# Taking 21 readerless products of ones out of TensorE's order

## The diff under test

The 21 entries `warm:0` to `warm:20` leave PE_TABLE. No other entry changes its bank or its place relative to the rest; the table is only wrapped anew, and the function `warm` stays without a caller. Of the lines of the diff, rewrapped ones aside, these are what changes:

```diff
-warm:0@2 turn:pro0@3 kv:0@5 qT:0@4 raw:0@7 warm:1@5 raw:1@3 kvT:0@0 v:0@5
+turn:pro0@3 kv:0@5 qT:0@4 raw:0@7 raw:1@3 kvT:0@0 v:0@5
...
-rwkv_out:1@1 values:77 values:78 values:79 out:15@4 warm:2@6
-heads:3@5 warm:3@6 warm:4@1 warm:5@6 project:3@7 warm:6@5 warm:7@6 warm:8@4 warm:9@6 warm:10@4 warm:11@7 ffn_bias:2:1@1 ffn_bias:3:1@0 warm:12@3
-warm:13@4 turn:ffn2_1@2 turn:ffn1_2@4 turn:ffn1_3@2 hidden:2:1:0@4 hidden:3:1:0@5
+rwkv_out:1@1 values:77 values:78 values:79 out:15@4
+heads:3@5 project:3@7 ffn_bias:2:1@1 ffn_bias:3:1@0
+turn:ffn2_1@2 turn:ffn1_2@4 turn:ffn1_3@2 hidden:2:1:0@4 hidden:3:1:0@5
...
-ffn_out:2:1 ffn_out:3:1 ffn_bias:1:2@5 warm:14@1 turn:rwkv_2@1 rk:2@3 turn:rwkv_3@7 warm:15@1 rv:2@2 rk:3@3 warm:16@0
-rv:3@2 rr:3@3 rr:2@2
+ffn_out:2:1 ffn_out:3:1 ffn_bias:1:2@5 turn:rwkv_2@1 rk:2@3 turn:rwkv_3@7 rv:2@2 rk:3@3
+rv:3@2 rr:3@3 rr:2@2
...
-ffn_out:2:2 ffn_out:3:2 warm:17@0 warm:18@5 warm:19@4 warm:20@1
+ffn_out:2:2 ffn_out:3:2
```

More of the change, by code:

```diff
@@ L93 @@
 PE_TABLE = """
[L94 to L133, removed]
@@ L134 @@
-step:145@0 step:146@6 step:147@5 step:148@1 step:149@7 step:150@4 step:151@3 step:152@0 values:72@2 values:73 rr:1@5 step:153@6 step:154@4 step:155@3
-step:156@1 step:157@0 out:14@7 values:74 values:75 values:76 step:158@4 step:159@3 rwkv_out:1@1 values:77 values:78 values:79 out:15@4 warm:2@6
-heads:3@5 warm:3@6 warm:4@1 warm:5@6 project:3@7 warm:6@5 warm:7@6 warm:8@4 warm:9@6 warm:10@4 warm:11@7 ffn_bias:2:1@1 ffn_bias:3:1@0 warm:12@3
-warm:13@4 turn:ffn2_1@2 turn:ffn1_2@4 turn:ffn1_3@2 hidden:2:1:0@4 hidden:3:1:0@5 hidden:2:1:1@2 hidden:3:1:1@3 hidden:2:1:2@7 hidden:3:1:2@6
@@ L138 @@
-hidden:2:1:3@4 hidden:3:1:3@2 ffn_out:2:1 ffn_out:3:1 ffn_bias:1:2@5 warm:14@1 turn:rwkv_2@1 rk:2@3 turn:rwkv_3@7 warm:15@1 rv:2@2 rk:3@3 warm:16@0
-rv:3@2 rr:3@3 rr:2@2 hidden:1:2:0@2 hidden:1:2:1@4 rwkv_out:2@3 hidden:1:2:2@0 hidden:1:2:3@7 rwkv_out:3@2 ffn_out:1:2 ffn_bias:2:2@7 turn:ffn2_2@2
-turn:ffn2_3@0 ffn_bias:3:2@6 hidden:2:2:0@4 hidden:3:2:0@5 hidden:2:2:1@0 hidden:3:2:1@1 hidden:2:2:2@3 hidden:3:2:2@2 hidden:2:2:3@4 hidden:3:2:3@5
-ffn_out:2:2 ffn_out:3:2 warm:17@0 warm:18@5 warm:19@4 warm:20@1
+turn:pro0@3 kv:0@5 qT:0@4 raw:0@7 raw:1@3 kvT:0@0 v:0@5 raw:2@1 raw:3@4 turn:pro1@7 content:0:1@0 content:0:0@6 restack:0:0@2 restack:0:1@7
@@ new lines @@
+restack:0:2@3 restack:0:3@0 raw:8@2 raw:4@1 kv:1@5 restack:1:0@6 restack:1:1@0 restack:1:2@7 restack:1:3@2 restack:2:0@4 restack:2:1@0 restack:2:2@6
+raw:5@4 raw:9@3 restack:2:3@7 restack:3:0@6 restack:3:1@5 restack:3:2@2 piece:0@1 restack:3:3@7 raw:6@4 piece:1@6 piece:2@3 kvT:1@5 piece:3@1 qT:1@6
+piece:4@3 raw:10@1 piece:5@6 piece:6@3 piece:7@0 v:1@5 piece:8@3 piece:9@1 piece:10@5 restack:4:0@2 restack:4:1@4 piece:11@6 piece:12@3 maximum:0@1
+restack:4:2@5 restack:4:3@0 restack:5:0@1 raw:7@2 piece:13@6 raw:11@1 piece:14@5 piece:15@0 restack:5:1@4 restack:5:2@6 piece:16@5 restack:5:3@7
@@ new lines @@
+maximum:1@3 restack:6:0@4 piece:17@5 restack:6:1@3 restack:6:2@6 step:0@5 piece:18@1 raw:12@3 piece:19@7 piece:20@4 piece:21@1 restack:6:3@6
+piece:22@2 step:1@0 piece:23@5 step:2@2 step:3@7 restack:7:0@4 restack:7:1@5 restack:7:2@1 maximum:2@2 piece:24@4 restack:7:3@0 raw:13@6 piece:25@2
+piece:26@3 step:4@1 step:5@0 piece:27@5 piece:28@4 values:0@7 values:1 step:6@2 piece:29@3 piece:30@5 piece:31@4 content:1:1@7 out:0@6 piece:32@3
+piece:33@5 piece:34@4 step:7@1 step:8@0 piece:35@2 piece:36@6 piece:37@3 step:9@5 values:2@4 values:3 piece:38@2 piece:39@0 raw:14@6 maximum:3@2
@@ new lines @@
+step:10@5 piece:40@4 maximum:4@0 step:11@1 piece:41@2 raw:15@5 piece:42@1 content:1:0@0 piece:43@2 step:12@3 piece:44@4 step:13@1 piece:45@6 out:1@2
+step:14@3 step:15@4 piece:46@5 piece:47@1 values:4@6 values:5 values:6@5 maximum:5@4 step:16@1 step:17@6 step:18@7 out:2@3 step:19@4 piece:48@1
+step:20@2 step:21@6 piece:49@3 piece:50@7 values:7 values:8@4 values:9 piece:51@5 piece:52@3 piece:53@0 step:22@6 piece:54@1 step:23@7 step:24@2
+step:25@6 piece:55@3 step:26@5 step:27@7 out:3@2 step:28@0 piece:56@6 values:10 values:11 maximum:6@2 piece:57@5 piece:58@3 piece:59@6 step:29@1
@@ new lines @@
+step:30@7 piece:60@2 piece:61@0 values:12@4 values:13 heads:0@5 step:31@7 piece:62@2 out:4@3 piece:63@0 values:14 values:15 maximum:7@2 step:32@1
+step:33@6 out:5@0 step:34@3 step:35@4 step:36@1 step:37@5 piece:64@0 step:38@6 step:39@7 piece:65@2 piece:66@3 project:0@4 piece:67@0 piece:68@2
+piece:69@5 piece:70@1 piece:71@3 piece:72@6 values:16@0 values:17 values:18 step:40@5 piece:73@2 piece:74@3 step:41@7 step:42@1 piece:75@6 piece:76@4
+piece:77@2 step:43@5 step:44@3 piece:78@6 step:45@7 piece:79@1 step:46@4 step:47@5 values:19 values:20@3 maximum:8@1 piece:80@6 out:6@0 piece:81@2
@@ new lines @@
+piece:82@7 piece:83@4 piece:84@1 values:21 values:22 values:23 piece:85@6 out:7@4 piece:86@5 piece:87@6 piece:88@1 heads:1@0 step:48@4 step:49@5
+step:50@3 step:51@2 project:1@0 step:52@7 step:53@5 piece:89@3 piece:90@4 step:54@1 step:55@6 piece:91@7 piece:92@2 piece:93@3 step:56@5 piece:94@4
+values:24@1 values:25 values:26 step:57@6 piece:95@5 piece:96@2 step:58@7 step:59@6 maximum:9@3 values:27 values:28 values:29 abs_sum@2 piece:97@7
+piece:98@1 turn:ffn1_0@6 piece:99@0 piece:100@4 piece:101@2 piece:102@1 piece:103@7 piece:104@6 step:60@0 step:61@3 step:62@4 step:63@5 step:64@1
@@ new lines @@
+piece:105@2 piece:106@0 piece:107@7 piece:108@3 step:65@6 step:66@4 step:67@2 piece:109@5 step:68@0 piece:110@1 piece:111@7 values:30@6 values:31
+values:32 maximum:10@7 step:69@5 piece:112@1 step:70@0 step:71@4 out:8@3 piece:113@7 piece:114@2 piece:115@5 piece:116@0 piece:117@1 piece:118@4
+values:33 values:34 values:35 step:72@3 piece:119@5 step:73@1 piece:120@6 step:74@2 piece:121@0 step:75@7 step:76@3 out:9@5 piece:122@1 step:77@0
+piece:123@4 piece:124@6 step:78@2 step:79@5 step:80@7 piece:125@1 piece:126@3 piece:127@0 piece:128@4 piece:129@2 values:36@6 values:37 values:38
@@ new lines @@
+values:39 piece:130@7 step:81@3 piece:131@2 piece:132@0 piece:133@4 step:82@5 hidden:0:1:0@7 piece:134@1 piece:135@3 hidden:0:1:1@2 piece:136@0
+piece:137@1 hidden:0:1:2@5 piece:138@3 piece:139@4 piece:140@0 piece:141@7 ffn_bias:0:1@2 step:83@3 maximum:11@5 piece:142@4 piece:143@1
+hidden:0:1:3@0 ffn_out:0:1 step:84@5 step:85@3 step:86@1 step:87@7 step:88@4 step:89@2 values:40 values:41 values:42@0 maximum:12@5 step:90@3
+step:91@1 step:92@7 step:93@4 values:43 values:44 values:45 out:10@6 step:94@5 step:95@4 turn:rwkv_0@1 step:96@2 step:97@5 step:98@4 step:99@7
@@ new lines @@
+piece:144@6 piece:145@3 values:46 values:47 values:48@5 step:100@1 step:101@3 piece:146@2 piece:147@4 step:102@0 step:103@6 piece:148@1 piece:149@7
+out:11@3 piece:150@2 piece:151@0 values:49 values:50 values:51 piece:152@3 step:104@4 step:105@2 piece:153@6 step:106@0 piece:154@1 piece:155@3
+heads:2@4 step:107@6 rv:0@7 piece:156@4 piece:157@3 step:108@0 piece:158@1 piece:159@6 rk:0@2 step:109@4 step:110@1 maximum:13@3 project:2@0
+piece:160@6 values:52 values:53 values:54 step:111@3 piece:161@2 piece:162@4 piece:163@1 step:112@0 step:113@6 step:114@3 step:115@7 step:116@2
@@ new lines @@
+step:117@4 step:118@0 piece:164@6 step:119@1 turn:ffn1_1@3 values:55 values:56@7 piece:165@6 piece:166@3 piece:167@4 hidden:1:1:0@2 piece:168@5
+piece:169@6 piece:170@0 ffn_bias:1:1@1 hidden:1:1:1@3 hidden:1:1:2@4 hidden:1:1:3@5 piece:171@2 piece:172@6 step:120@4 piece:173@0 piece:174@3
+piece:175@5 ffn_out:1:1 step:121@6 step:122@3 step:123@0 maximum:14@4 step:124@5 step:125@2 values:57 values:58 values:59 values:60 out:12@1
+step:126@4 step:127@0 step:128@3 step:129@5 turn:rwkv_1@6 step:130@2 piece:176@4 piece:177@1 piece:178@0 piece:179@3 values:61 values:62 values:63
@@ new lines @@
+piece:180@4 piece:181@0 piece:182@5 step:131@6 step:132@3 step:133@2 step:134@4 piece:183@1 piece:184@0 piece:185@6 piece:186@7 values:64@5 values:65
+step:135@0 piece:187@2 piece:188@4 piece:189@1 step:136@6 step:137@3 step:138@7 step:139@0 piece:190@2 piece:191@6 rk:1@4 step:140@1 step:141@7
+step:142@2 maximum:15@3 values:66 values:67 values:68 step:143@6 rv:1@0 out:13@2 values:69 values:70 values:71 step:144@3 step:145@0 step:146@6
+step:147@5 step:148@1 step:149@7 step:150@4 step:151@3 step:152@0 values:72@2 values:73 rr:1@5 step:153@6 step:154@4 step:155@3 step:156@1 step:157@0
@@ new lines @@
+out:14@7 values:74 values:75 values:76 step:158@4 step:159@3 rwkv_out:1@1 values:77 values:78 values:79 out:15@4 heads:3@5 project:3@7 ffn_bias:2:1@1
+ffn_bias:3:1@0 turn:ffn2_1@2 turn:ffn1_2@4 turn:ffn1_3@2 hidden:2:1:0@4 hidden:3:1:0@5 hidden:2:1:1@2 hidden:3:1:1@3 hidden:2:1:2@7 hidden:3:1:2@6
+hidden:2:1:3@4 hidden:3:1:3@2 ffn_out:2:1 ffn_out:3:1 ffn_bias:1:2@5 turn:rwkv_2@1 rk:2@3 turn:rwkv_3@7 rv:2@2 rk:3@3 rv:3@2 rr:3@3 rr:2@2
+hidden:1:2:0@2 hidden:1:2:1@4 rwkv_out:2@3 hidden:1:2:2@0 hidden:1:2:3@7 rwkv_out:3@2 ffn_out:1:2 ffn_bias:2:2@7 turn:ffn2_2@2 turn:ffn2_3@0
@@ L142 @@
```

(2 more changed lines are left out.)

## What the kernel has to compute

```python
x = x + attn_a(layernorm(x))   # 16 heads, low-rank q and kv, rotary part, causal softmax
x = x + ffn(layernorm(x))      # ternary weights, 128 -> 512 -> 128, gelu, biases
x = x + attn_b(layernorm(x))   # RWKV: token shift, k, v, r; exp(k), a decayed scan, sigmoid gate
x = x + ffn(layernorm(x))      # the same weights again
```

```python
scores = where(causal, q @ k.T * scale, -inf);  out = softmax(scores) @ v @ W_o
h = gelu(x @ ternary(W1).T + b1);               out = h @ ternary(W2).T + b2
rwkv = sigmoid(r) * (wkv / wk);                 out = rwkv @ Wo.T
```

## The kernel as it stood

| what | before |
| --- | --- |
| median of 3 runs | 253.4 us (252.75, 253.4, 263.65) |
| the profiled execution, its own time | 252.68 us |
| its span, slowest core (core 4) | 250.9 us |
| spans of all 8 cores | 249.3, 248.4, 249.7, 248.3, 250.9, 248.3, 250.6, 247.7 us |
| granted clock of all 8 cores | 1.0, 1.0, 1.0, 1.0, 0.993, 1.0, 0.993, 1.0 |
| TensorE busy | 226.0 us, 90% |
| VectorE busy | 192.9 us, 77% |
| ScalarE busy | 160.8 us, 64% |
| products of ones: matmuls, from first to last start | 42, from 1.1 to 249.2 us |

### Profiler output for the unedited kernel

How to read it: one execution, slowest core, us unless ns; L and a number is a source line. 1 busy time by engine, 2 the same in 40 slices (tenths; PEclk the granted TensorE clock), 3 DMA queues, 4 the chain that set the end, 5 groups by cost and what they waited for, 6 DMA issues and landing times.

```text
span 250.9 us, 5223 instructions; the slowest of 8 cores (247.7 to 250.9 us)
## 1 busy us (share of the span) xinstructions
PE 226.0 (90%) x1678; PEld 157.7 (63%) x1678; DVE 192.9 (77%) x607; ACT 160.8 (64%) x338; POOL 100.5 (40%) x130
## 2 busy tenths in 40 slices
PE   1787987898999999999989999999999999988687
PEld 0443544555666676757668658666777676777567
DVE  5337894899999999999998995387987888463580
ACT  2047985977946874747585556864695748934564
POOL 3178989476524331221578921300301105331140
PEclk9999997999999999999999999999999999999999
DMA  6561255967691885587630000000000000000001
GB/s 172 173 143 18 58 80 83 132 103 108 72 129 37 103 124 90 108 156 152 84 59 4 0 0 5 1 3 0 3 3 1 3 1 4 0 4 0 0 0 44
DMA packets 8122, 14.18 MB, mean 57 GB/s; under 512 B 1146, under 2 KB 2170, under 8 KB 8090
## 3 DMA queue, kind: packets, MB, share of 16 engines
q1 hardware_dynamic: 7248, 12.26, 29.4%
q10 hardware_dynamic: 576, 1.03, 1.5%
q0 software_dynamic: 272, 0.56, 1.4%
HBM read 4.02 MB, written 0.26 MB: 17 GB/s over the span
## 4 chain that ended last, share of the span: by engine, by line
PE 37%; DVE 19%; issue 4%; SPq 2%; DMA 2%; ACT 1%; POOL 1%; DVEq 0%; POOLq 0%
PE shared L612 9%; PE shared L639 8%; PE shared L590 6%; DVE mx L1033 6%; DVE shared L1030 5%; PE shared L678 3%; PE shared L696 2%; SPq L1344 1%; PE shared L495 1%; PE shared L708 1%; DMA k<-cont 1%; PE shared L648 1%; DVE mx L1030 1%; PE shared L709 1%; PE shared L487 1%
## 5 line engine op out<-in xcount | busy, mean ns | idle before, releaser
L850 ACT ACTIVATE probs<-shared 128x512 f32<-128x512 f32 (+1 forms) x160 | 79.1, 569 | 34.6 <-PE shared L612 18.7
L590 PE MATMUL shared<-k,q 121*128 121x512 f32 (+2 forms) x192 | 62.6, 403 | 5.0 <-issue 3.0
L1030 DVE CUSTOM_DVE_ANT_0 shared<-shared,future_strip 128x128 f32<-128x128 f32 (+3 forms) x128 | 61.3, 500 | 5.5 <-PE shared L590 5.0
L612 PE MATMUL shared<-q,k 123*128 123x256 f32 x320 | 56.2, 299 | 0.6 <-DMA q<-m_parts 0.5
L612 PEld LDWEIGHTS shared<-q,k 123*128 123x128 f32 x320 | 45.6, 189 | 9.2 <-issue 3.4
L1033 DVE TENSOR_REDUCE mx<-shared 128x1 f32<-128x512 f32 x64 | 43.9, 686 | 6.7 <-PE shared L590 6.4
L590 PEld LDWEIGHTS shared<-k,q 121*128 121x128 f32 x192 | 32.7, 191 | 20.5 <-issue 7.9
L1260 POOL TENSOR_SCALAR_AFFINE_SELECT probs<-probs 128x256 f32<-128x256 f32 x48 | 19.9, 427 | 62.7 <-ACT probs L850 62.2
L639 PE MATMUL shared<-probs,v_all 128*32 128x256 f32 (+1 forms) x640 | 38.4, 363 | 0.2
L639 PEld LDWEIGHTS shared<-probs,v_all 128*32 128x32 f32 x640 | 17.1, 109 | 15.7 <-issue 4.5
L1198 POOL TENSOR_TENSOR rstd<-var_eps,half_neg 128x1 f32<-128x1 f32 (+2 forms) x13 | 9.6, 742 | 38.5 <-DVE var_eps L958 38.5
(11 more groups left out here) (149 smaller groups left out, 340.7 us busy)
## 6 DMA issues: line engine op xcount, KB each, us to landing
q<-rope SPq DMA_DIRECT2D x12, 256.0 KB
q<-cont SPq DMA_DIRECT2D x24, 64.0 KB
k<-cont SPq DMA_DIRECT2D x24, 64.0 KB
k<-rope SPq DMA_DIRECT2D x6, 256.0 KB, 6.5
k<-probs SPq DMA_DIRECT2D x6, 256.0 KB, 5.6
table<-rope_table SPq DMA_DIRECT2D x2, 512.0 KB, 6.9
w_early<-early ACTq DMA_DIRECT2D x1, 640.0 KB, 9.0
xs<-x SPq DMA_DIRECT2D x2, 256.0 KB, 4.2
```

The source lines that it names most:

```text
L590: give(nc.tensor.matmul(ps[:, 0:wide], q_stack[i // HB][0:FLAG_ROW + 1, HG * g + h, i % HB * P:(i % HB + 1) * P], k_stack[kh][0:FLAG_ROW + ...
L612: ins = nc.tensor.matmul(ps[:, hh * Q:(hh + 1) * Q], k_stack[j // HB][0:NROW, h, j % HB * P:(j % HB + 1) * P], q_stack[c * Q // H][0:NROW, ...
L850: freed(nc.scalar.activation(dst, src, ACT.Exp, scale=SCALE), "step", n)
L1030: ins = nc.vector.tensor_tensor_reduce(ps, ps, future_strip[:, H - width:H], 1.0, NEVER, ALU.add, ALU.max, accum_out=dst)
```

## Timing with the edit

The edit cost 0.76% of the run time.

The kernel became slower: the comparison gives a ratio of 1.0076 to the kernel before, 95% interval 1.0063 to 1.0088, with medians of 254.16 and 252.75 us over 17 executions each. That is 1.4 to 1.9 us, clear of noise, where the forecast was a small gain. Two of the 17 executions after the change ran in a slower state of the chip (262.42 and 268.69 us) and are left out of the comparison; the median of the other 15 is 254.13 us. The profiled execution, 256.19 us, is the longest of those 15.

What follows compares the result with a forecast made beforehand. In the last 30 us a chain of addition, layernorm, transpose and product, not TensorE, was taken to set the pace. Gains summed to 0.2 to 0.7 us, called 0.4 us; forecast 252.9 us, 8 in 10 between 251.8 and 255.8 us.

Steps and rivals of the forecast that it cites:

- Likeliest, most cores keep the clock: From 224 to 227 us: 1.4 of 2.70 us TensorE busy time stays, above 0.81 and 0.88 us, so most keep full clock.
- A fall costs one core about 1.5 us: Price of a clock fall on one core, taken from two cores with a fall ending 1 to 2 us behind the others.
- The idle 0.30 us goes: Before the transpose waiting for the copy of xf, bank shared with unit 1's transpose: 0.30 us saved, and little more.
- About half of 0.47 us at the start: Product at 14.72 us delays the rope products by 0.47 us; about half the gain lost again waiting for GpSimd and DMA.
- The four behind the last job are worth nothing: At the kernel's end: four products of ones run beside the store, so removing them gains nothing.
- The other side of the forecast: Every core at half clock through the last ffn and RWKV products, some 10 us of dense matmuls: 258.5 us.

## Review

### Why the prediction was wrong

The prediction was 252.9 us, a gain of 0.2 to 0.7 us; the measured medians are 252.75 us before and 254.16 us after, ratio 1.0076. The time lies inside the stated range of 251.8 to 255.8 us, which had room for some falls of the clock, but the direction was wrong. The 252.9 us itself is not the outcome of its sum: 0.4 us off the median of the three times known then, 253.4 us, is 253.0 us, and off 252.75 us it is 252.35 us.

**The main cause.** Without the products of ones TensorE's granted clock falls to half (0.50) on six of eight cores, at 221.0 to 226.6 us: in the thin stretch behind the last attention products, where the engine waits for copies and then for the layernorms of units 2 and 3, or as the dense ffn products behind it begin. Those products then run at half speed. On the core that ended last the stretch from the last output projection to the next ffn bias took 10.93 us in place of 7.78 us, with the sixteen `hidden` matmuls at 3.86 us in place of 2.28 us. With the twelve products of ones between the last attention product and the first ffn product of units 2 and 3 put back, and the other nine left out, the kernel took 252.94 us, ratio 1.0004; with the nine put back and the twelve left out 253.78 us, ratio 1.0044. With all 21 still waiting in their places but computing nothing it took 254.59 us, ratio 1.0074, so it is the activity that was lost and not an order or a wait.

**"Likeliest, most cores keep the clock": this step failed.** It estimated that 1.4 us of TensorE's busy time would be left of the stretch from 224 to 227 us of core 4, and compared that with two cores near 40 us, of which one fell at 0.81 us busy of 3 and one did not at 0.88 us; since 1.4 us was above both, it took most cores to be safe. Three things were wrong with it. First, the stretch: on three cores (0, 2 and 5) the clock fell within 0.9 us of the start of the last output projection, while on core 4 before the stretch that was looked at begins 1.1 us behind that projection. Second, the measure: a busy time read from one stage did not carry to another. On core 4 after, 1.00 us and not 1.4 us was left from 224 to 227 us, and this core kept 1.00. And cores 0 and 4 after did the same work, busy 1.47 us each of 220 to 223 us and 2.07 us each of 220 to 223.6 us; core 0 fell at about 223.7 us, core 4 did not. The busy time does not decide by itself; the same program in the same execution goes both ways. Third, the count: the metric is the slowest of eight cores, four of which (the even ones) end some 2.5 us behind the others already, so it is enough that one of those falls. Over 15 executions 57 of 60 odd cores, which never lay below a mean clock of 1.0 in 19 executions of the kernel before, did so after.

**"A fall costs one core about 1.5 us": held as a size for most falls, and was not added to the time.** From the projection to the next ffn bias core 0 took 9.40 us where core 4, at full clock, took 7.79 us, so 1.6 us. The falls of cores 3, 5, 6 and 7 cost 1.1 to 1.6 us, but that of core 2, which stayed at half for about 10 us and not 7 us like core 0, cost 3.15 us. Averaged over the 15 executions even cores ended at 252.1 us and odd ones at 249.5 us, against 250.5 and 248.0 us in 19 executions of the kernel before: about 1.5 us for each kind. The forecast gave this price to none of the cores that set the end.

**"The idle 0.30 us goes": missed, and small.** This is the wait ahead of the last transpose before the ffn, for a copy out of the PSUM bank that the two share. On core 4 after, which kept its clock, the transpose of unit 1 did come earlier (its copy at 224.25 us), but the transposes of units 2 and 3 still stood at 225.92 and 226.51 us, and the idle 0.30 us ahead of the second now waits for VectorE's xn. Two waits had ended at nearly the same time, and only one of them was taken away. The stretch took 7.79 us, against 7.77 us before.

**"About half of 0.47 us at the start" (a product of ones ahead of the rope products): neither shown nor refuted.** With the two products at the start and the four at the end alone left out the kernel took 252.56 us, ratio 0.9989 (0.9975 to 1.0003).

**"The four behind the last job are worth nothing"** agrees with the same run, which can't tell them from the two at the start.

**The other side of the forecast,** 258.5 us with every core at half through the last ffn and RWKV products, had the right place and kind of loss and too long a stay: the clock came back about 3.6 us after the first `hidden` product began on core 0 and about 5.7 us after it on core 2, the worst core (1.00 from 234 us on), and the RWKV stretch ran at full speed again.

The Trainium skill, "TensorE: Matmul & The Clock Gate", Part 1, says that the ratio which the activity monitor grants is binary, half or full. The trace agrees: windows inside a fall read 0.50, those outside 1.00, and a value between, such as 0.62 or 0.82, stands only where a window holds an edge. The same part says that how many matmuls of one kernel run slow at its start varies from run to run. In the last 30 us the traces show the like: in one profiled execution of the changed kernel core 1 kept 1.00 from 220 to 228 us, in another it read 0.50 from 224 to 228 us.

### What to carry to other kernels

Work without a reader is not idle time to be reclaimed when it stands in TensorE's waits ahead of dense products; before it is taken out, ask which products come next and what they cost at the lower clock. A busy time at which the clock held on one core is no floor, and with eight cores the question is the chance that any of the late ones falls. To find out which of many such products earn their place, put them back in groups by stage: here twelve carried the whole loss within the interval, six of those most of it (ratio 1.0016), and the six at the start and the end nothing that could be measured.

### What the runs showed of the hardware that was not expected

- The clock can fall behind a busier stretch than one where it held: on core 5 after the change it fell at about 221.0 us with TensorE busy 1.74 us of the 3 us before; near 40 us one core had fallen at 0.81 us busy of 3, and another had held at 0.88 us.
- The granted clock of the records reads 1.00 from the start, though on core 4 before the change two matmuls of 512 columns took 2.08 us at 12.86 us and the same kind took 1.02 us at 15.03 us. At the start the durations, not the granted clock, tell the level.
- A fall in the RWKV stretch cost less than most of those ahead of the ffn. With the twelve products of ones ahead of the first ffn put back and the three among the RWKV products left out, two cores were at half from about 234 to 240 us; from the ffn bias of unit 1 to the end they took 21.2 and 21.3 us against 20.2 us on the others, so 1.1 us and not 1.6 us. With those three products in place too no core fell there.
